# Routing weights applied when rows are scattered, and expert outputs summed by adding gathers

**Profiler page.** How to read it: one execution, slowest core, us unless ns; L and a number is a source line. 1 busy time by engine, 2 the same in 40 slices (tenths; PEclk the granted TensorE clock), 3 DMA queues, 4 the chain that set the end, 5 groups by cost and what they waited for, 6 DMA issues and landing times. The chain is left out here.

```text
span 1134.3 us, 21513 instructions
## 1 busy us (share of the span) xinstructions
PE 769.4 (68%) x6824; PEld 480.9 (42%) x6824; DVE 928.7 (82%) x842; ACT 565.3 (50%) x847; POOL 575.7 (51%) x391
## 2 busy tenths in 40 slices
PE   1777862035559897888779788978978987433335
PEld 1734441002226555555456455545645653111124
DVE  5579975899999878888788688877978879999973
ACT  0213155523347776677667576766767765222100
POOL 4002067777027555555556455654655557577720
PEclk9689896555658988999899899989989897555568
DMA  9991016853038897999899899989988899333332
GB/s 341 339 340 42 0 63 217 280 181 111 17 87 240 258 264 218 259 272 267 229 254 266 228 253 264 273 221 270 263 255 232 260 271 269 89 107 100 98 100 91
DMA packets 190417, 232.26 MB, mean 205 GB/s; under 512 B 51169, under 2 KB 146786, under 8 KB 190050
## 3 DMA queue, kind: packets, MB, share of 16 engines
q1 hardware_dynamic: 181090, 205.61, 62.8%
q0 software_dynamic: 9216, 25.18, 7.1%
HBM read 153.52 MB, written 77.07 MB: 203 GB/s over the span
## 5 line engine op out<-in xcount | busy, mean ns | idle before, releaser
L949 DVE TENSOR_TENSOR_SCAN H<-ps,U 128x1024 f32<-128x1024 f32 x256 | 582.6, 2285 | 74.9 <-ACT ps L674 72.0
L674 ACT ACTIVATE ps<-ps,Acur 128x1024 f32<-128x1024 f32 x256 | 279.1, 1090 | 263.4 <-PE ps L1113 263.2
L577 POOL TENSOR_TENSOR U<-X,B 128x1024 f32<-128x1024 f32 x100 | 237.1, 2371 | 307.8 <-DMA X<-g_d 213.3
L1113 PE MATMUL ps<-PK,sel 24*128 24x512 bf16 x824 | 162.0, 459 | 222.3 <-DVE H L949 119.8
L1102 PE MATMUL ps<-H,CB 128*32 128x128 f32 x4096 | 244.0, 395 | 9.4 <-DVE H L949 5.7
L1102 PEld LDWEIGHTS ps<-H,CB 128*32 128x32 f32 x4096 | 146.4, 132 | 91.2 <-issue 33.8
L1113 PEld LDWEIGHTS ps<-PK,sel 24*128 24x128 bf16 x824 | 43.5, 94 | 331.6 <-issue 280.2
L1171 PE MATMUL ps<-XT,WE 128*128 128x128 f32 x720 | 106.1, 294 | 36.1 <-DMA WE<-w_exp_dram 36.0
L577 POOL TENSOR_TENSOR U<-GS,B 128x1024 f32<-128x1024 f32 x50 | 118.8, 2375 | 9.1 <-DVE H L949 5.3
L1171 PEld LDWEIGHTS ps<-XT,WE 128*128 128x128 f32 x720 | 97.1, 203 | 56.0 <-issue 40.1
L608 POOL DMA_INDIRECT WE<-yg_d,slot x96 | 93.8, 977 | 39.9 <-issue 22.7
(11 more groups left out here) (146 smaller groups left out, 651.8 us busy)
## 6 DMA issues: line engine op xcount, KB each, us to landing
X<-g_d SPq DMA_DIRECT2D x200, 256.0 KB, 5.0
WE<-w_exp_dram SPq DMA_DIRECT2D x182, 256.0 KB, 3.7
xg_d<-CB SPq DMA_DIRECT2D x23, 1024.0 KB, 11.2
XG<-xg_d SPq DMA_DIRECT2D x92, 256.0 KB, 4.7
yg_d<-YO SPq DMA_DIRECT2D x90, 256.0 KB, 4.9
PK<-pk_d SPq DMA_DIRECT2D x64, 128.0 KB, 4.6
pk_d<-GS SPq DMA_DIRECT2D x16, 256.0 KB, 3.7
X<-x_dram SPq DMA_DIRECT2D x4, 512.0 KB, 5.6
```

Source lines behind the costliest of these rows:

```text
L577: nc.gpsimd.tensor_tensor(U[:, c % 4, :], rows, B2[:, b * L:(b + 1) * L], ALU.mult).then_inc(u_pool, 1)
L674: nc.scalar.activation(a_tile(c), a_tile(c), ACT.Exp, scale=Acur[:, b, pair:pair + 1]).then_inc(a_ready, 1)
L949: V.tensor_tensor_scan(H[:, (s // GRP % 2) * GRP + s % GRP, :], a_tile(s), U[:, s % 4, :], 0.0, ALU.mult, ALU.add).then_inc(scan_done, 1)
L1113: return mm(ps[:, bank, :], sel[32 * g:32 * g + ROWS, c % SUB, :], PK[32 * g:32 * g + ROWS, c // SUB % NPK, :], start=True, stop=True)
```

**Starting point.**

| what | value |
|---|---|
| time, median of 3 runs | 1135.75 us (1134.67 to 1143.85) |
| the profiled execution's own time | 1136.17 us |
| its span in the trace | 1134.3 us |
| VectorE busy | 928.7 us (82%), 842 instructions |
| TensorE busy, matmuls | 769.4 us (68%) |
| ScalarE busy | 565.3 us (50%) |
| GpSimd busy | 575.7 us (51%) |
| DMA, software queue (scatters and gathers) | 9216 packets, 25.18 MB, 7.1% of 16 engines |
| VectorE by fortieths of the span, tenths busy | 5579975899999878888788688877978879999973 |
| GpSimd by fortieths | 4002067777027555555556455654655557577720 |
| DMA by fortieths | 9991016853038897999899899989988899333332 |

**Reference program.**

```
xn = layernorm(x)
# branch 1: h = exp(dt * A) * h + dt * b * xn per channel and state (64), y = sum over states of h * c
out1 = (y + layernorm(xn) * D) @ out_proj.T        # layernorm(xn) also feeds the scan
# branch 2: 6 of 64 experts for each token
w = 2.5 * score / sum(score of the 6)              # route_w[token, expert]
h = x2d @ w1[e]                                    # for each chosen expert e
a = relu(h)**2 * route_w[:, e]
routed = sum over e of a @ w2[e]
out = x + out1 + relu(x2d @ w_up)**2 @ w_down + routed
```

**Change tried.** The expert's hidden layer is relu squared, so a token row scaled by the root of its weight gives an expert output scaled by the weight. ScalarE now scales each row by that root into one of six buffers, from which GpSimd scatters. The root is one Sqrt on ScalarE followed by one refining step on VectorE, right before VectorE's work for the state-space inputs. ScalarE weighs 6, 4, 4 and 4 rows in the four parts of that work and then three rows in each step of block 0. GpSimd first adds all 16 tiles of the shared expert, and scatters after that. At the end 96 gathers add into XN within the DMA, one routing rank after the other over the 16 tiles; each waits for the gather of the rank before on the same tile. The ring of 12 buffers and the VectorE sums are gone.

```diff
-COMB = 9
+NW = 6
+WEIGHED = (6, 10, 14, 18)
...
-RING = 12
...
+        sw = sb("sw", [P, TT, TOPK])
...
         small = H[:, 14, 192:1024]
         ltri = H[:, 15, 512:576].bitcast(bf16)
         onesb = H[:, 15, 576:640].bitcast(bf16)
+        XW = YO[:, 0:NW // 2, :, :].rearrange("p a u d -> p (a u) d")
         st6 = sb("st6", [P, TT, 6])
         mapv = sb("mapv", [P, 2], u32)
...
-        scattered = sem("scattered")
+        w_ready = sem("w_ready")
+        w_root = sem("w_root")
+        sw_ready = sem("sw_ready")
+        weighed = sem("weighed")
+        s_sc = [sem(f"rows_scattered{b}") for b in range(NW)]
...
-        comb = sem("comb")
...
         s_mx = [sem(f"moe_loaded{b}") for b in range(MBUF)]
         s_mo = [sem(f"moe_stored{b}") for b in range(MBUF)]
         s_yT = sem("yT_loaded")
-        s_g = [sem(f"rows_gathered{b}") for b in range(RING)]
+        s_g = [sem(f"rows_added{t}") for t in range(TT)]
         s_os = [sem(f"out_stored{b}") for b in range(2)]
-        def row(n):
-            return WE[:, n % RING // 4, n % 4 // 2, n % 2 * D:(n % 2 + 1) * D]
         def at_least_0(value):
...
             for it in range(PRE):
                 body(it, False)
-            sp.wait_ge(scattered, 16 * TT * TOPK)
+            for b in range(NW):
+                sp.wait_ge(s_sc[b], 16 * TT * TOPK // NW)
             load_inputs(0, 0)
             load_weights(0, 0)
             load_inputs(1, 1)
...
                         .then_inc(sel_ready, 1)
             pool.wait_ge(sel_ready, 4 * PARTS)
-            def scatter(k, t):
+            def scatter(n):
+                k, t = n // TT, n % TT
+                pool.wait_ge(weighed, n + 1)
                 pool.indirect_dma_start(xg_d, bass.IndirectOffsetOnAxis(ap=slot[:, k, t:t + 1].bitcast(u32), axis=0),
-                                        XN[:, t, :], None).then_inc(scattered, 16)
+                                        XW[:, n % NW, :], None).then_inc(s_sc[n % NW], 16)
             def body(it):
                 for s in range(SL):
...
                     pool.wait_ge(sh_copied, t + 1)
                     nc.gpsimd.tensor_tensor(X[:, t, :], shared_out[t % 2], X[:, t, :], ALU.add).then_inc(sh_ready, 1)
-            add_shared(0, TT - 4)
+            add_shared(0, TT)
             pool.wait_ge(slots_ready, 1)
             pool.wait_ge(zeros_stored, 16 * ((NXT + 7) // 8 + 4))
-            for k in range(TOPK):
-                for t in range(TT):
-                    scatter(k, t)
-                if k == 0:
-                    add_shared(TT - 4, TT)
+            for n in range(TT * TOPK):
+                scatter(n)
             for it in range(PRE):
                 body(it)
             with pool.Fori(PRE, BLK - 1) as it:
...
             for par in range(MBUF):
                 pool.wait_ge(s_mo[par], 16 * (NPAIR // MBUF + 1))
             pool.wait_ge(s_we[NPAIR % MBUF], 32 * (NPAIR // MBUF + 1))
-            for t in range(TT):
-                for k in range(TOPK):
-                    n = t * TOPK + k
-                    pool.wait_ge(comb, at_least_0(n - RING + 1))
-                    pool.indirect_dma_start(row(n), None, yg_d,
-                                            bass.IndirectOffsetOnAxis(ap=slot[:, k, t:t + 1].bitcast(u32), axis=0))\
-                        .then_inc(s_g[n % RING], 16)
+            pool.wait_ge(x_again, 16)
+            for k in range(TOPK):
+                for t in range(TT):
+                    if k:
+                        pool.wait_ge(s_g[t], 16 * k)
+                    pool.indirect_dma_start(XN[:, t, :], None, yg_d,
+                                            bass.IndirectOffsetOnAxis(ap=slot[:, k, t:t + 1].bitcast(u32), axis=0),
+                                            compute_op=ALU.add).then_inc(s_g[t], 16)
         @block.scalar
...
                         act.wait_ge(sh_ready, at_least_0(t - 1))
                         nc.scalar.copy(shared_out[t % 2], ps[:, s % 2, 0:D]).then_inc(sh_copied, 1)
+            def weigh(first, last):
+                for n in range(first, min(last, TT * TOPK)):
+                    k, t = n // TT, n % TT
+                    if n == 0:
+                        act.wait_ge(sw_ready, 1)
+                    if n >= NW:
+                        act.wait_ge(s_sc[n % NW], 16 * (n // NW))
+                    nc.scalar.activation(XW[:, n % NW, :], XN[:, t, :], ACT.Copy, scale=sw[:, t, k:k + 1])\
+                        .then_inc(weighed, 1)
             shared_steps(0, SH_CUT[1])
+            act.wait_ge(w_ready, 1)
+            nc.scalar.activation(sw[:, :, :], wn[:, :, :], ACT.Sqrt).then_inc(w_root, 1)
             for q in range(4):
                 act.wait_ge(z_ready, q + 1)
                 nc.scalar.activation(e_t, e_t, ACT.Exp).then_inc(e_ready, 1)
...
                     nc.scalar.copy(prt3[:, 2 * kind + 1, :], res[:, kind, :]).then_inc(part1_ready, 1)
                 if q == 0:
                     shared_steps(SH_CUT[1], SH_CUT[2])
+                weigh(WEIGHED[q - 1] if q else 0, WEIGHED[q])
             def decay(it, c):
...
                         nc.scalar.copy(GS[:, act_slot(c), 512 * k:512 * k + 512], ps[:, 5, :]).then_inc(g_copied, 1)
                     if moe and s == SL - 1:
                         outputs(it, m - 1, MPI - 1)
+                    if isinstance(it, int) and it < PRE:
+                        weigh(WEIGHED[3] + 3 * s, WEIGHED[3] + 3 * s + 3)
                     if s % GRP == 5:
                         evac_group(it * 4 + s // GRP - 1, (s // GRP - 1) % 2)
...
             link(V.tensor_scalar(wsum, wsum, 1e-20, None, ALU.add))
             link(V.reciprocal(wsum, wsum))
             link(V.tensor_scalar(wsum, wsum, SCALE, None, ALU.mult))
-            link(V.tensor_tensor(wn[:, :, :], wn[:, :, :], wsum.unsqueeze(2).broadcast_to((P, TT, TOPK)), ALU.mult))
+            V.tensor_tensor(wn[:, :, :], wn[:, :, :], wsum.unsqueeze(2).broadcast_to((P, TT, TOPK)), ALU.mult)\
+                .then_inc(w_ready, 1)
             for q in range(4):
                 n = JN["prefix", q]
...
                 link(V.tensor_reduce(rc[:, 256 + 16 * k:272 + 16 * k], t64(ra), AX.X, ALU.add))
             V.tensor_copy(slot[:, :, :], rc[:, 256:256 + 96].rearrange("p (k t) -> p k t", k=TOPK))\
                 .then_inc(slots_ready, 1)
+            dve.wait_ge(w_ready, 1)
+            dve.wait_ge(w_root, 1)
+            inv = small[:, 660:756].rearrange("p (t k) -> p t k", k=TOPK)
+            link(V.tensor_scalar(inv, sw[:, :, :], 1e-18, None, ALU.max))
+            link(V.reciprocal(inv, inv))
+            link(V.tensor_tensor(inv, inv, wn[:, :, :], ALU.mult))
+            link(V.tensor_tensor(inv, inv, sw[:, :, :], ALU.add))
+            V.tensor_scalar(sw[:, :, :], inv, 0.5, None, ALU.mult).then_inc(sw_ready, 1)
             for q in range(4):
...
                         product(it, s + 1, 1)
                     if not beyond(it, s + ULEAD) and not on_gpsimd(it, s + ULEAD):
                         product(it, s + ULEAD, 0)
-                    if isinstance(it, int) and it == BLK - 1 and s >= COMB:
-                        for n in range(TT * TOPK * (s - COMB) // (SL - COMB), TT * TOPK * (s - COMB + 1) // (SL - COMB)):
-                            combine(n)
-            def combine(n):
-                t, k = n // TOPK, n % TOPK
-                dve.wait_ge(s_g[n % RING], 16 * (n // RING + 1))
-                if n:
-                    dve.wait_ge(comb, n)
-                else:
-                    dve.wait_ge(x_again, 16)
-                V.scalar_tensor_tensor(XN[:, t, :], row(n), wn[:, t, k:k + 1], XN[:, t, :], ALU.mult, ALU.add)\
-                    .then_inc(comb, 1)
             for c in range(ULEAD):
                 product(0, c, 0)
...
                     xv = xnT[:, h, b * L:(b + 1) * L].rearrange("p (c r) -> p r c", r=PERIOD)
                     zv = H[:, 2 * h + b, :].rearrange("p (c r) -> p r c", r=PERIOD)
                     V.scalar_tensor_tensor(zv, xv, vec[:, h, 3:4], yv, ALU.mult, ALU.add).then_inc(z2_ready, 1)
-            dve.wait_ge(comb, TT * TOPK)
             for t in range(TT):
+                dve.wait_ge(s_g[t], 16 * TOPK)
                 dve.wait_ge(fin_mm, t + 1)
                 if t < 2:
                     dve.wait_ge(s_mo[t % 2], 16 * (NPAIR // MBUF + 1))
```

**Estimate beforehand.** VectorE was taken to set the end in the last block, with the adding gathers perhaps taking over. Terms: -47 (sums gone) + 6 (root) + 10 (scatters) = -31 us, so about 1104 us, range 1086 to 1132.

**Outcome.** New time over old: 1.0206, so slower.

| | before | after |
|---|---|---|
| median of 10 runs each | 1138.22 us | 1161.87 us |
| lowest to highest | 1134.67 to 1144.49 us | 1153.68 to 1167.38 us |
| span of the profiled execution | 1134.3 us | 1163.1 us |
| VectorE busy | 928.7 us | 886.0 us |
| ScalarE busy | 565.3 us | 609.5 us |

The ratio after to before is 1.0206, 95% interval 1.0173 to 1.0239: 2% slower. VectorE did lose 43 us of work, and the kernel still ends later. The page after shows where to look. In the second part (busy tenths in 40 slices of 29.1 us), VectorE falls to 2, 0 and 2 in slices 38 to 40, while GpSimd stays at 8, with a 6 in the last slice.

What follows compares the result with a forecast made beforehand.

Steps and rivals of the forecast that it cites:

- Removing the sums from VectorE: Last block: without 96 sums, 22 scan steps take 3.31 us each; scan 31 starts near 1043 instead of 1090, 47 us.
- One adding gather costs GpSimd about 1.25 us with its gap: Kernel's end: 0.95 us plus an issue gap each; 96 gathers end near 1080, almost together with the scans, near 1087.
- the condition that adding costs little more: Last gathers: gathers and scans finish almost together, provided that adding in the DMA costs little more than copying.
- the forecast (960 plus the 16 us of delay): Last block: gathers wait until the rows of XN are reloaded, near 960 us; start delays were 6 and 10 us.
- The strongest way to the other side: Last gathers: adding takes 2.6 us each, 96 last 250 us from 975, end near 1230; slower by over 1%: 0.12.
- The root costs 6 us: Start: root follows ScalarE's shared-expert steps, finished at 156.0, while VectorE, having the slots at 151, waits; 6 us.
- Three scatters a step cost block 0 10 us: Block 0: three scatters take 3.8 us against a 3.31 us step; 26 steps lose 12 us, slack hides two.
- the 2 us allowed for: Block 0: slack assumed to hide two of the 12 us lost to scatters, leaving 10 us.
- 3.31 us a step: Block 0: scan step without sums, by the spacing of ScalarE's exponentials; also used for the last block's 22 steps.
- 16 us were forecast: Start and block 0: 6 us for the root and 10 us for the scatters.

**Why the prediction was wrong.**

The prediction was 1104 us (1086 to 1132), faster; the kernel took 1161.87 us, slower. The main cause is that an adding gather occupies GpSimd 1.54 us instead of 0.95 us: 96 in a row take 177 us and not 120, and they end the kernel. With plain copying gathers in their place, and everything else as changed, the kernel took 1110.72 us, 29 us below the kernel before in the same set of runs.

- *Removing the sums from VectorE lets the scans end 47 us earlier in the last block.* Right. Scan 9 to scan 31 took 75.7 us instead of 120.4, a gain of 44.7 us. It could not be cashed in: VectorE then waited 40.7 us for the first finished tile.
- *One adding gather costs GpSimd about 1.25 us with its gap, so 96 end together with the scans.* This is the step that failed. The price was taken from the copying gather, on the condition that adding costs little more. No row of an adding gather stood behind that condition. It is 1.85 us with its gap, 96 x 0.59 us = 57 us more of GpSimd in all. Of these the kernel felt 51 us (1161.87 against 1110.72 with copying gathers); with copying gathers no engine waited for one, and what follows the scans held the end. That the gathers start at 978 us, within 2 us of the forecast (960 plus the 16 us of delay), is partly luck: with the start as before they began at 964.2, and the delay was some 14 us.
- *The strongest way to the other side: the DMA's reading and rewriting makes a gather take over 2.6 us, ending near 1230 us.* The right place but the wrong engine and size. In a stretch of 33 us with little else than gathers the DMA engines were busy half the time (share 0.51). Halving the bytes of an adding gather left it at 1.54 us on GpSimd, and halving its rows brought it to 1.41 us (median).
- *The root costs 6 us, because it stands behind ScalarE's shared-expert steps.* Right: VectorE waited 6.96 us, and the first scan started 6.9 us late.
- *Three scatters a step cost block 0 10 us.* Over-sized: 4.1 us. ScalarE did wait for scatters 26.3 us in 32 pieces, but the first 20 steps of the block took 69.2 us before and after, so there was more slack than the 2 us allowed for, and 3.4 of the 4.1 us are a single wait. Block 0 had been slower than 3.31 us a step before too: scan 0 to scan 29 took 101.1 us, 3.49 us a step. The root and the scatters together delay the first scan of block 1 by 11.1 us, where 16 us were forecast. In the whole kernel, the weighed scatter with the old sums cost 8.4 us by the medians, and 14 us with the 5.7 us added back that those sums saved by multiplying by 1 instead of a weight; where the 3 us between 11 and 14 arise is not shown.

With the measured price the sum comes out: a start of the gathers at 978 us, 177 us of them, 3.8 us to land, an addition, and some 4 us for the last store and the end of the program give 1163 us, the span of the trace. The adding gathers alone, put into the kernel before without any weighing, took 1152.07 us against 1139.73: slower without any help from the start.

The Trainium skill, page "DMA: Bandwidth & Descriptors", section "Anatomy of one DMA — SWDGE (gpsimd) path", lists descriptor generation as "small, variable" and says that many descriptors can be emitted before the incremental cost shows. This case agrees with the second half: 64 rows instead of 128 save 0.13 us of 1.54. On the first half, the whole instruction takes GpSimd 0.95 us, and 1.54 us when it adds; how much of that is descriptor generation no run here shows. In a row of 96 that time, not the landing of 3.9 us, sets the pace.

The same page of the Trainium skill, section "SWDGE vs HWDGE vs iDMA", allows accumulating DMAs from GpSimd only. By that rule the adding gathers can't be issued from another engine as well; no run here tried one.

**What to carry to other kernels.**

When work moves from a busy engine into a DMA, price the engine that issues the transfers, in the exact form that it will issue: a row for the copying form is not a price for the adding form. Then put the new serial chain beside the gain: 96 x 1.85 us was longer than the 122 us of scans and sums that it was to relieve, however idle the DMA engines were. A gain on one engine counts only up to the next chain's end, here 40 us of VectorE waiting.

**What the runs showed of the hardware.**

- An indirect gather that adds f32 into SBUF holds GpSimd 1.54 us, a copying one 0.946 us. Neither moved by more than 0.01 us when a row was halved to 512 bytes. With 64 rows instead of 128 the adding one took 1.41 us (median).
- An adding gather lands 3.9 us after its start (median), a copying one 2.8 us, both from the source views. It was the spacing of 1.85 us and not the landing that counted, since two gathers on one tile stand 16 apart.
- For the same 25.18 MB the software queue of the changed kernel moved 18432 packets, and 9216 with copying gathers in their place: an adding gather goes out in more and smaller packets.
- Multiplying by a constant instead of a per-partition weight made the same VectorE sum 0.425 us instead of 0.484 us.
